# A vision block on one core: the value product in three passes over full-width tiles, and a new order of the step

## What was changed

`vo` is split into a float32r high and low part. Each `values` call now computes a full tile (128 rows of `zT` as weights) for one head q of the pairs, in three passes over 512 columns. The result bank then holds both places in its two partition halves, so each half is evicted by itself into `vw`: six half-height copies a duo on ACT, two on DVE (`move_vw`). Values of tile 1 use banks 0 and 1, those of tile 0 banks 2 and 3. On PE all values come after both scores and both mixes; ACT, DVE and POOL have their parts of the step reordered. `vw` has other SBUF space, shared with nothing during preparation but the raw weights.

```diff
-        vo = sb("vo", [P, 2, PAIRS, D], at=one)
+        vo_hi = sb("vo_hi", [P, 2, PAIRS, D], F32R, at=one)
+        vo_lo = sb("vo_lo", [P, 2, PAIRS, D], F32R, at=one)
+        vw_ps = [bank[2:4], bank[0:2]]
...
# GpSimd
-                    shift(n, 0)
-                    shift(n, 1)
-                    divide(n, 0)
-                    divide(n, 1)
+                    for e in range(2):
+                        shift(n, e)
+                        divide(n, e)
...
# ScalarE
-            def take_vw(n, e, a):
-                act.wait_ge(vw_ready, n.count(4, 2 * e + a + 1))
-                if a == 0:
+            def take_vw(n, e, q):
+                act.wait_ge(vw_ready, n.count(4, (q + 3) if e == 0 else (q + 1)))
+                if q == 0:
                     until(act, pv_ready, n.count(2, e - 1))
-                act.activation(vw[:, e, a, :, :], wide[a][:, :].rearrange("p (t f) -> p t f", f=D),
-                               ACT.Copy).then_inc(vw_done, 1)
+                for a in range(2 if e == 1 else 1):
+                    act.activation(vw[q * IMAGES:(q + 1) * IMAGES, e, a, :, :],
+                                   vw_ps[e][q][a * IMAGES:(a + 1) * IMAGES, :].rearrange("p (t f) -> p t f", f=D),
+                                   ACT.Copy).then_inc(vw_done, 1)
...
                 if n.real():
-                    take_vw(n, 0, 0)
                     exponent(n, 0)
-                    take_vw(n, 0, 1)
-                    take_vw(n, 1, 0)
-                    exponent(n, 1)
-                    take_vw(n, 1, 1)
+                    for e in (1, 0):
+                        for q in range(2):
+                            take_vw(n, e, q)
                 if key.real():
                     take_z(key)
-                if last.real():
-                    take_z2(last)
                 if emb.real():
                     take_x(emb, 1, 0)
                     take_x(emb, 1, 1)
                 if n.real():
+                    exponent(n, 1)
                     take_p(n, 0)
+                if last.real():
+                    take_z2(last)
...
# TensorE
-            def values(n, e, a):
+            def values(n, e, q):
                 if e == 0:
-                    pe.wait_ge(kq_done, n.count(4, a + 3))
-                else:
-                    pe.wait_ge(vw_done, n.count(4, a + 1))
-                lhs = zT[:, e, a * IMAGES:(a + 1) * IMAGES]
-                for q in range(2):
-                    mm = pe.matmul(wide[a][q * IMAGES:(q + 1) * IMAGES, :], lhs, vo[:, q, :, :], start=True, stop=True)
-                mm.then_inc(vw_ready, 1)
+                    pe.wait_ge(kq_done, n.count(4, q + 3))
+                elif n.plus(2).real():
+                    pe.wait_ge(xT_done, n.count(4, q + 9))
+                o, vo = vw_ps[e][q], (vo_hi[:, q, :, :], vo_lo[:, q, :, :])
+                pe.matmul(o[:, :], zT_hi[:, e, :], vo[0], start=True, stop=False)
+                pe.matmul(o[:, :], zT_hi[:, e, :], vo[1], start=False, stop=False)
+                pe.matmul(o[:, :], zT_lo[:, e, :], vo[0], start=False, stop=True).then_inc(vw_ready, 1)
...
                         scores(n, e)
                     if prev.real():
                         mix(prev, e)
-                    if n.real():
-                        values(n, e, 0)
-                        values(n, e, 1)
+                if n.real():
+                    for e in (1, 0):
+                        for q in range(2):
+                            values(n, e, q)
                 turn_both(n)
...
# VectorE
+            def move_vw(n, q):
+                dve.wait_ge(vw_ready, n.count(4, q + 3))
+                if q == 0:
+                    until(dve, pv_ready, n.count(2, -1))
+                dve.tensor_copy(vw[q * IMAGES:(q + 1) * IMAGES, 0, 1, :, :],
+                                vw_ps[0][q][IMAGES:P, :].rearrange("p (t f) -> p t f", f=D)).then_inc(vw_moved, 1)
...
                 if n.real():
-                    mask_and_max(n, 0)
+                    apply_mask(n, 0)
+                    maximum(n, 0)
+                    apply_mask(n, 1)
                 finish_norms(n)
                 if n.real():
-                    mask_and_max(n, 1)
                     sum_and_invert(n, 0)
+                    maximum(n, 1)
+                    move_vw(n, 0)
+                    move_vw(n, 1)
+                if key.real():
+                    dve.wait_ge(zT_done, key.count(1, 1))
+                    dve.tensor_tensor(zT_lo[:, :, :], zT[:, :, :], zT_hi[:, :, :].bitcast(F32),
+                                      ALU.subtract).then_inc(zT_lo_done, 1)
                 if prev.real():
                     add_attention(prev, 0)
                     add_attention(prev, 1)
...
+                if n.real():
+                    sum_and_invert(n, 1)
                 if n.plus(3).real():
                     pack(n.plus(3), 0, 0)
-                if n.real():
-                    sum_and_invert(n, 1)
-                if key.real():
-                    dve.wait_ge(zT_done, key.count(1, 1))
-                    dve.tensor_tensor(zT_lo[:, :, :], zT[:, :, :], zT_hi[:, :, :].bitcast(F32),
-                                      ALU.subtract).then_inc(zT_lo_done, 1)
```

More of the change, by code:

```diff
@@ L176, in build @@
         tw_raw = sb("tw_raw", [P, K_PATCH], at=one)
[L177 to L180, removed]
+        raw = ExitStack()
+        wq_raw = sb("wq_raw", [P, PAIRS, D], at=raw)
+        wk_raw = sb("wk_raw", [P, PAIRS, D], at=raw)
+        wv_raw = sb("wv_raw", [P, PAIRS, D], at=raw)
+        wo_raw = sb("wo_raw", [P, HEADS * DH], at=raw)
+        raw.close()
+        vw = sb("vw", [P, 2, 2, PAIRS, D], at=one)
         woT = sb("woT", [P, PAIRS, D], at=one)
@@ L194, in build @@
         kq = sb("kq", [P, HEADS, 2, P], at=one)
-        vw = sb("vw", [P, 2, 2, PAIRS, D], at=one)
         sm = sb("sm", [P, 2, HEADS, IMAGES], at=one)
@@ L259, in build @@
         kq_ready, kq_done = sem("kq_ready"), sem("kq_done")
-        vw_ready, vw_done = sem("vw_ready"), sem("vw_done")
+        vw_ready, vw_done, vw_moved = sem("vw_ready"), sem("vw_done"), sem("vw_moved")
         s_ready, masked, max_done, shifted, exp_done, sum_done, inv_done, p_ready = \
@@ L533, in _ @@
                                ACT.Copy, scale=DH ** -0.5).then_inc(prep_hi, 1)
+            for q in range(2):
+                act.wait_ge(prep_pe, 6 + q)
+                act.activation(vo_hi[:, q, :, :], bank[6 + q][:, :].rearrange("p (t f) -> p t f", f=D),
+                               ACT.Copy).then_inc(prep_hi, 1)
             def guess_rstd(n):
@@ L731, in turn_x @@
                     until(pe, kq_done, m.count(4, h - 7))
+                elif m.plus(-2).real():
+                    pe.wait_ge(vw_done, m.count(6, 2 * h - 10))
                 for k in range(3):
@@ L768, in keys @@
                     pe.wait_ge(zT_lo_done, m.count(1, 1))
-                if i >= 2:
-                    until(pe, vw_done, m.count(4, i - 3))
+                if m.plus(-1).real():
+                    if i < 2:
+                        pe.wait_ge(vw_done, m.count(6, 2 * i - 4))
+                    else:
+                        pe.wait_ge(vw_done, m.count(6, i - 3))
+                        pe.wait_ge(vw_moved, m.count(2, i - 3))
                 for q in range(2):
@@ L808, in mix @@
                 pe.wait_ge(pT_done, m.count(2, e + 1))
-                pe.wait_ge(vw_done, m.count(4, 2 * e + 2))
                 if e == 0:
+                    pe.wait_ge(vw_done, m.count(6, 6))
+                    pe.wait_ge(vw_moved, m.count(2, 2))
                     until(pe, h1_done, m.count(2, 0))
@@ L849, in _ @@
             pe.wait_ge(mlp_w_in, MLP_DMAS * 16)
-            pe.wait_ge(vw_done, 2 * TILES)
+            pe.wait_ge(vw_done, 6 * DUOS)
+            pe.wait_ge(vw_moved, 2 * DUOS)
             pe.transpose(bank[3][:, 0:FT], b1_rows[:, :], ident[0:FT, 0:FT])
@@ L962, in _ @@
             for q in range(2):
-                dve.wait_ge(prep_pe, 6 + q)
-                dve.tensor_copy(vo[:, q, :, :], bank[6 + q][:, :].rearrange("p (t f) -> p t f", f=D)).then_inc(prep_ev, 1)
+                dve.wait_ge(prep_hi, 3 + q)
+                dve.tensor_tensor(vo_lo[:, q, :, :], bank[6 + q][:, :].rearrange("p (t f) -> p t f", f=D),
+                                  vo_hi[:, q, :, :].bitcast(F32), ALU.subtract).then_inc(prep_ev, 1)
             dve.wait_ge(bias_in, 16)
@@ L1010, in finish_norms, with apply_mask @@
                         norm_apply(1, e, h1[:, e, :], z2[:, e, :], z2_ready)
-            def mask_and_max(n, e):
+            def apply_mask(n, e):
                 dve.wait_ge(s_ready, n.count(2, e + 1))
@@ L1017, in mask_and_max, with maximum @@
                                   mask[:, :, :], ALU.min).then_inc(masked, 1)
+            def maximum(n, e):
                 dve.wait_ge(masked, n.count(2, e + 1))
                 dve.tensor_reduce(smax[:, e, :], sm[:, e, :, :], AX.X, ALU.max).then_inc(max_done, 1)
```

(2 more changed lines are left out.)

## The computation

```python
h = tok(x, w, b, 16)                                # 64 images, 14 x 14 patches, width 128
h = h + attn(layernorm(h), Wq, Wkv, Wo)             # attention ACROSS the images at each place
h = h + ffn(layernorm(h), router_w, W1, b1, W2, b2) # 6 experts weighted per image

# attn, h is (SEQ = 64 images, BATCH = 196 places, 128), 8 heads of 64
q = h @ Wq.T;  k, v = split(h @ Wkv.T)
scores = einsum('qbhd,kbhd->qkbh', q, k) / 8        # then the causal mask
prob = softmax(scores, axis=1)
attn_vec = einsum('qkbh,kbhd->qbhd', prob, v)
return attn_vec @ Wo.T
```

## Baseline

| what | value |
|---|---|
| time, median of 3 | 1120.87 us |
| profiled execution, its time / its span | 1120.5 us / 1118.8 us |
| granted TensorE clock, whole span | 0.988 |
| busy, whole span | PE 96%, DVE 70%, ACT 65%, POOL 21% |
| busy in 300 to 420 us | PE 120.00, DVE 80.44, ACT 75.41, POOL 32.06 us |
| granted clock in 300 to 420 us | 1.00 |
| `vw` eviction on ACT, 128x512 | 588 ns mean, x196 |
| scores matmuls (L796) | 605 ns mean, x392 |

### Profiler output for the unedited kernel

One profiled execution on the slowest core, in us unless ns is written; L12 is line 12 of the kernel. 1 busy time (PEld: TensorE's weight loads), 2 busy tenths in 40 slices (PEclk: granted clock), 3 DMA queues, 4 the chain that ended last, 5 costly groups with the idle time before them and its releaser, 6 DMA issues.

```text
span 1118.8 us, 23658 instructions
## 1 busy us (share of the span) xinstructions
PE 1075.0 (96%) x7935; PEld 860.9 (77%) x7935; DVE 787.5 (70%) x2227; ACT 722.9 (65%) x1573; POOL 232.1 (21%) x255
## 2 busy tenths in 40 slices
PE   3899999999999999999999999999599999999998
PEld 2677777777777777777777777776389999999997
DVE  1566676766677666766667777777668888888887
ACT  1456666666656666565666666666378888888886
POOL 2122233222232222322222322222300000000000
PEclk9999999999999999999999999999789999999999
DMA  9760706062515332451426061000001111111111
GB/s 177 150 105 11 110 12 107 8 108 40 80 29 91 59 56 48 72 83 32 77 42 106 15 97 19 11 11 10 25 15 45 44 44 43 43 43 43 43 44 47
DMA packets 114622, 62.77 MB, mean 56 GB/s; under 512 B 90939, under 2 KB 114264, under 8 KB 114520
## 3 DMA queue, kind: packets, MB, share of 16 engines
q1 hardware_dynamic: 114232, 60.98, 30.1%
q10 hardware_dynamic: 288, 0.46, 0.2%
HBM read 48.58 MB, written 12.85 MB: 55 GB/s over the span
## 4 chain that ended last, share of the span: by engine, by line
PE 93%; DVE 3%; SPq 1%; DMA 1%; ACT 1%; POOL 0%; issue 0%; DVEq 0%; ACTq 0%
PE bank L785 14%; PE bank L745 12%; PE bank L697 11%; PE bank L695 11%; PE bank L696 11%; PE bank L796 8%; PE bank L815 7%; PE bank L734 6%; PE bank L912 4%; PE bank L803 4%; PE bank L757 2%; PE bank L926 1%; SPq L289 1%; DMA xbuf<-in_x 1%; PE bank L762 1%; DVE newt L976 0%
## 5 line engine op out<-in xcount | busy, mean ns | idle before, releaser
L468 POOL TENSOR_TENSOR sm<-sm,smax 128x512 f32<-128x512 f32 x98 | 102.1, 1042 | 526.4 <-DVE smax L1019 526.4
L553 ACT ACTIVATE vw<-bank 128x512 f32<-128x512 f32 x196 | 115.1, 588 | 147.6 <-PE bank L785 147.6
L785 PE MATMUL bank<-vo,zT 128*64 128x512 f32 x784 | 185.1, 592 | 0.4 <-ACT vw L553 0.4
L646 ACT ACTIVATE g<-bank,b_col 128x392 f32<-128x392 f32 x256 | 150.5, 588 | 53.6 <-PE bank L697 44.2
L561 ACT ACTIVATE kq<-bank 128x512 f32<-128x512 f32 x196 | 117.2, 598 | 95.3 <-PE bank L697 77.4
L1016 DVE TENSOR_TENSOR sm<-bank,mask 128x512 f32<-128x512 f32 x98 | 67.5, 688 | 134.0 <-PE bank L796 133.9
L745 PE MATMUL bank<-twT,xT 128*128 128x128 f32 x1176 | 152.0, 280 | 0.3 <-ACT xT L546 0.3
L1192 DVE TENSOR_TENSOR g_lo<-g,g_hi 128x392 fp32r<-128x392 f32 x192 | 108.6, 566 | 54.0 <-ACT g_hi L654 51.2
L745 PEld LDWEIGHTS bank<-twT,xT 128*128 128x128 f32 x1176 | 140.7, 194 | 2.0 <-ACT xT L546 0.5
L815 PEld LDWEIGHTS bank<-vw,pT 128*64 128x64 f32 x1568 | 92.2, 137 | 55.0 <-issue 54.4
L475 POOL TENSOR_TENSOR pe_<-pe_,sinv 128x512 f32<-128x512 f32 x98 | 105.5, 1077 | 53.4 <-DVE sinv L1025 53.4
(11 more groups left out here) (135 smaller groups left out, 2137.6 us busy)
## 6 DMA issues: line engine op xcount, KB each, us to landing
xbuf<-in_x SPq DMA_DIRECT2D x84, 448.0 KB, 10.1
h_dram<-h SPq DMA_DIRECT2D x98, 64.0 KB, 2.1
h_in<-h_dram SPq DMA_DIRECT2D x64, 98.0 KB
out<-o_sb SPq DMA_DIRECT2D x64, 98.0 KB
w_raw<-in_L_ffn_W SPq DMA_DIRECT2D x2, 511.5 KB
w_raw<-in_L_ffn_W SPq DMA_DIRECT2D x2, 448.0 KB
tw_raw<-in_L_tok_w ACTq DMA_DIRECT2D x1, 384.0 KB, 3.7
wq_raw<-in_L_attn_Wq SPq DMA_DIRECT2D x1, 256.0 KB, 4.4
```

The lines of the kernel that those rows point to most:

```text
L553: act.activation(vw[:, e, a, :, :], wide[a][:, :].rearrange("p (t f) -> p t f", f=D), ACT.Copy).then_inc(vw_done, 1)
L646: act.activation(g[:, ring(j, s, halves, 4), :], bank[ring(j, s, halves, 3)][:, 0:PT], ACT.Gelu, bias=b1_col[:, t:t + 1]).then_inc(gelu_do ...
L785: mm = pe.matmul(wide[a][q * IMAGES:(q + 1) * IMAGES, :], lhs, vo[:, q, :, :], start=True, stop=True)
```

## Measured

Faster: a run takes 1.3% less time than it did.

The kernel after takes 1105.66 us, the median of four runs (1105.15 to 1106.4), against 1120.78 us for the kernel before on the same chip: a ratio of 0.9867, with a 95% interval of 0.9849 to 0.9884. The profiled execution has a span of 1103.5 us. That is 15.1 us less; 28.9 us were forecast, inside a range that reached to 1106.

A forecast was written before the change was run, and what follows sets the result against it. The prediction took TensorE to bound the first stage. From 1120.9 us it took 33 for the values and added 6 for waits and preparation, about 1093 us; it named 1092 us, range 1084 to 1106.

The forecast's parts named there:

- TensorE is the bound and one step repeats 49 times: First stage: the chain of waits is TensorE alone, one step of two tiles taking 15.44 us, 49 times.
- a pass of 512 columns takes 0.23 us: Values on TensorE: estimated by the slope from 256 columns (0.12 us) and 392 (0.18 us); 12 passes take 2.76 us.
- The saving in the passes, 0.68 us a step: Values group on TensorE: 3.44 us a step falls to 2.76, saving about 33 us over 49 steps.
- only 0.10 to 0.15 us a step comes back in waits: TensorE's new order in each step: lost slack returns this much of the saving, 5 to 7 us in all.
- Scores of tile 1 waiting for the mask of tile 0: Scores directly after the mix: mask ends at 401.95 against an issue at about 401.9, a stall of about 0.1 us.
- stay fed: TensorE's projections, like both transposes of probabilities, were to get their inputs in time despite the added copies.
- the turns of z2 and z are just in time behind the norms: Turns after the values, about 6.4 us into the step; DVE ends the norms, about 2.5 us long, at about 6.2.
- keys, probabilities and preparation add next to nothing: zT_lo over 1 us early for keys, probability transposes fed, preparation gaining two small evictions, under 2 us.
- The way to the slower side: Scores miss by 0.4 and turns by 0.5 us a step, 0.9 against 0.68: about 1131 us; chance of slower 0.06.
- The sum: Whole kernel: 1120.9 − 33 + 6, given as about 1093 us, with 1092 us then named as the prediction.
- the same: Outcome for the whole kernel that its time stays the same, chance 0.03, beside 0.91 faster and 0.06 slower.

## Looking back

### Why the prediction was right in direction and range, and half off in size

The main cause of the measured 15.1 us: each step spends less of TensorE's time on the value product. Three passes over 512 columns at about 0.23 us replace plain float32 at 0.86 us for each of four results. With the plain float32 matmul put back alone, all else as after, the kernel took 1129.97 us: the passes are worth 24 us, and the rest of the change costs 9.5 us against before. The 45 steps between the first full one and the last took 13.6 us less. In the profiled executions another 1.6 us come from one stretch ahead of them (38 to 43 us), in which the kernel before was granted a clock of 0.66 and the kernel after 1.00, and which no edit touches.

- That TensorE is the bound and one step repeats 49 times: right for 46 of them. Those steps are TensorE with no gap above 0.01 us in the chain of waits, 15.44 and 15.13 us each; the first and the last two stand behind other engines as well.
- That a pass of 512 columns takes 0.23 us, by the slope from 256 and 392 columns: right; eleven of twelve take that. The saving in the passes, 0.68 us a step, was right too, as the run with plain float32 showed (values took 3.63 against 2.95 us).
- That only 0.10 to 0.15 us a step comes back in waits: this step failed. 0.37 us came back (0.68 − 0.31). It has three parts.
  - Scores of tile 1 waiting for the mask of tile 0: the wait was named, at about 0.1 us. It measured 0.23 us, 1.09 for 0.86 in the chain. I set the mask's end against the time at which the scores would be issued. I left out what lies behind the wait: the first weight load came 0.12 us after the mask's end (409.12 against 409.00), and only 0.03 us ahead of its matmul, where in the kernel before it ran 0.43 us ahead. With both mixes put ahead of these scores, the kernel took 1094.57 us.
  - That the projections "stay fed": wrong. Six copies in a row on ScalarE (3.67 us) hold xT up; the second projection took 1.51 instead of 1.34 us, of which 0.10 is new, as the kernel before took 1.41. That ScalarE was only some 70% busy said nothing of this: what counted was where the burst stood. With its last copy moved behind xT, the kernel took 1096.69 us.
  - The first pass took 0.43 us, 0.20 more than the others. Its load of full-width weights, behind 64-column ones, did not run ahead of it; that this is the cause is read off the rows, as no run changed the width alone. I had not seen it. The turn of z2, which had stood at that change before (0.37 us), fell to 0.22, so the net is only 0.05 us.
- That the turns of z2 and z are just in time behind the norms: right that they don't wait, wrong in why. The norms took 1.7 us (410.88 to 412.57), not 2.5, and were done 1.5 us ahead of the turns (414.05), not 0.2.
- That keys, probabilities and preparation add next to nothing: right. The low part of zT was ready 1.6 us ahead of the keys (416.85 against 418.43), and the piece at 38 us starts only 0.1 us later than before.
- The way to the slower side, the scores and the turns missing by 0.9 us together, did not happen; the turns waited for nothing.
- The sum: its terms, 1120.9 − 33 + 6, give 1094 us and not 1093, with the preparation up to 1096, and no term leads to the 1092 I named. The measured 1105.66 us is inside the range by 0.3 us, and two of the four executions (1106.1 and 1106.4) were outside it: that the range held is in part luck. I gave 0.03 to "the same" while my range ran on into it: the gain of 1.3% is clear of noise, but by a threshold of 2% it is no more than that.

With the two waits taken out together the kernel took 1086.38 us, with a step of 14.74 us, 0.39 below that of the kernel after.

The Trainium skill, FP8 and Floating Point Precision, in "TensorE Precision Notes", says that true FP32 is four passes, of the high and low parts with each other. The trace agrees, as far as times can show it: with the 0.20 us of the first load off, plain float32 took (3.63 − 0.20) / 4 = 0.86 us for 512 columns, a quarter of which is 0.21 us, and three float32r passes of about 0.23 us took 0.69.

### What to carry to other kernels

A matmul that takes plain float32 may be split in three passes, and what that saves can be read from rows of both kinds with equal columns; here two 64-column matmuls side by side cost as much as one of full width (0.86 us), so the width was not what paid. On an in-order engine look, behind every reordering, at the first piece after each wait and at the first wait after each burst: a joint that lines up to 0.1 us on paper cost 0.23, and a burst of six copies on an engine that was 70% busy cost 0.10. Banks filled last should be those that are wanted last: with the passes kept and TensorE's old order put back, the kernel took 1170.33 us, 4.5% more than before, as its x transposes stood behind four copies out of the banks filled last.

### What the runs showed of the hardware

In these traces a change of weight width costs at both ends. From full width to 64 columns a group of scores takes 1.01 us of the chain instead of 0.86; from 64 columns to full width values take 0.20 us more at the start, in plain float32 (3.63 us) as in passes (0.43 us for the first), and the turn of z2 had 0.15 us more when it stood there. No run changed the width alone.

A copy of 64 partitions costs as much as one of 128: `vw` on ScalarE took 592 ns for 64x512 and 588 ns for 128x512. Halving across partitions adds a whole copy for each half.

A tiny instruction of VectorE was held while GpSimd worked. In the kernel before, the Newton step on 128x4 took 1.03 us; the timelines of VectorE and GpSimd of before:

```profile
402.78 1.03 DVE L976 SCALAR_TENSOR_TENSOR newt<-newt,guess 128x4 f32<-128x4 f32 x1
```

```profile
402.75 1.04 POOL L468 TENSOR_TENSOR sm<-sm,smax 128x512 f32<-128x512 f32 x1 [7.35 <-DVE smax L1019]
```

It starts and ends with GpSimd's subtraction, to within 0.03 us. After, with the norms moved behind the mask of tile 1, GpSimd is through at 410.84 and the same instruction, at 411.06, takes 0.16 us; this gave the norms back the 0.8 us by which I had put them too long. The Trainium skill, GPSIMD Engine Reference, in "Specifications", lists GpSimd's SBUF interface as shared with VectorE, with contention for instructions with two SBUF inputs, as this one is. Over whole traces the median of this instruction is 0.16 us in the kernel after and in the four runs that leave the norms where it has them, and 1.04 us in the kernel before and in the two runs that put the norms back ahead of the mask of tile 1, where GpSimd's subtraction starts at the same time (407.85 us, the instruction at 407.87, in the run with TensorE's old order). That it is the port was not tried here.
